# The last half steps of a product-key expert layer scattered by quarters, the input products of the experts moved to other steps, and small activations added on ScalarE

### Which function is being tuned?

```python
x  = layernorm(x + attn(x))             # x: (4, 1024, 128); attn is a gated linear scan
# product-key experts, on x as 4096 tokens of 128:
xn  = batch_norm(x) * gamma + beta
q   = xn @ w_q.T                         # 2 x 8 heads x 128
sim = einsum('bpnhd,hkpd->bpnhk', q, keys)       # 32 keys for each of two halves
s, i = top_k(sim, 8)
scores, pk = top_k(sx[..., :, None] + sy[..., None, :], 8)   # 8 of 64 sums
idx  = take_along_axis(ix * 32 + iy, pk)          # 8 experts of 1024, per head
o    = einsum('bnd,bnhkd->bnhk', x, key_in[idx])
o    = gelu(o) * softmax(scores)
y    = einsum('bnhk,bnhkd->bnd', o, key_out[idx])
out  = layernorm(x + y)
```

### What was edited?

- The inputs' products and Gelus of the eight token chunks are made at steps 1, 2, 3, 5, 7, 9, 11 and 13 in place of 1, 3, 5, ..., 15. The ring of Gelu results grows from 4 to 6 steps. The first two of the eight rounds of the first chunk's products run ahead of the loop.
- On ScalarE a one-column Gelu is put ahead of the copies of the similarities in the steps of a Gelu group, and a one-column Exp just ahead of the first evacuation of P, of the next step.
- The loops end at step 15. The last step's picking, weights (now on VectorE) and one-hot rows stand in a new order on every engine.
- The last three half steps are scattered by quarters: one matmul of 32 columns gives the high and the low part side by side, not summed. ScalarE copies the low part, and VectorE adds the high one (`both_parts`) and multiplies with the Gelu results.

```diff
--- before.py
+++ after.py
@@ -42,6 +42,8 @@
...
     NI, NJ = 64, 16
+    GL = 6
+    GELU_STEP = (1, 2) + tuple(range(3, NS - 2, 2))
     JR = NJ // 2
...
@@ -127,7 +130,7 @@
...
         at_gl = at_pn + 3 * AW
-        gl = arena[:, at_gl:at_gl + 4 * AW].rearrange("p (u j w) -> p u j w", u=4, j=NJ)
+        gl = arena[:, at_gl:at_gl + GL * AW].rearrange("p (u j w) -> p u j w", u=GL, j=NJ)
         zf = nat[:, 0:CH, :]
...
@@ -162,9 +165,20 @@
...
             wk_done whi_done wlo_done conv_done lists_mm lists_evac hoty_done hot_done
-            p_mm p_evac g_mm gelu_done a_done a_tail y2_mm zf_done st2_done mv2_done sd2 rstd2_done nmr2_done
+            p_mm p_evac g_mm gelu_done a_done q_mm low_out sum_done a_tail y2_mm zf_done st2_done mv2_done sd2 rstd2_done nmr2_done
             out_done stored""".split()
         s = {n: sem(n) for n in names}
+        LAST = 2 * NS - 3
+        quarter_base = (0, 4, 2)
+        def quarter(u, part):
+            m, hf, b = (LAST + u // 2) // 2, (LAST + u // 2) % 2, u % 2
+            at = slice(32 * hf + 16 * b, 32 * hf + 16 * b + 16)
+            sums = psum[:, quarter_base[u % 3] * 512:(quarter_base[u % 3] + 2) * 512].rearrange(
+                "p (t g w j) -> p w j t g", t=2, g=16, w=2)
+            return sums[:, part], pn[:, m % 3].rearrange("p j (t g) -> p j t g", t=2)[:, :, :, at]
 
...
@@ -292,21 +306,25 @@
...
                     js = slice(4 * r, 4 * r + 4)
-                    pool.tensor_tensor(gl[:, m % 4, js], pn[:, m % 3, js], gl[:, m % 4, js],
+                    pool.tensor_tensor(gl[:, m % GL, js], pn[:, m % 3, js], gl[:, m % GL, js],
                                        ALU.mult).then_inc(s["a_done"], 1)
 
-            for m in range(NS + 1):
-                if m < NS:
-                    candidate_sums(m)
+            for m in range(NS):
+                candidate_sums(m)
                 if m >= 1:
...
                     weigh(m - 3)
-                if m == NS:
-                    weigh(NS - 2)
-                if m < NS:
-                    candidate_codes(m)
-                    over_eighth(m)
+                candidate_codes(m)
+                over_eighth(m)
+            weigh(NS - 3)
+            pool.wait_ge(s["hot_done"], 2 * NS)
+            pool.wait_ge(s["p_evac"], LAST)
+            for r in range(4):
+                js = slice(4 * r, 4 * r + 4)
+                a = gl[:, (NS - 2) % GL, js].rearrange("p j (t g) -> p j t g", t=2)[:, :, :, 0:32]
+                pool.tensor_tensor(a, pn[:, (NS - 2) % 3, js].rearrange("p j (t g) -> p j t g", t=2)[:, :, :, 0:32], a,
+                                   ALU.mult).then_inc(s["a_done"], 1)
 
...
         def _(act):
@@ -436,12 +454,12 @@
...
             def gelus(q):
-                wait(act, "y2_mm", q * 2 - 2)
+                wait(act, "y2_mm", q * 2 - 4)
                 for r in range(JR):
                     if r == 2:
-                        signs(2 * q + 1)
+                        signs(GELU_STEP[q])
                     wait(act, "g_mm", q * JR + (r + 1))
-                    act.activation(gl[:, (2 * q) % 4:(2 * q) % 4 + 2, 2 * r:2 * r + 2, :].rearrange("p m j w -> p j m w"),
+                    act.activation(gl[:, (2 * q) % GL:(2 * q) % GL + 2, 2 * r:2 * r + 2, :].rearrange("p m j w -> p j m w"),
                                    b_g[r % 2].rearrange("p (j m w) -> p j m w", j=2, m=2), ACT.Gelu).then_inc(
...
@@ -476,36 +494,51 @@
...
             normed(1)
-            for m in range(NS + 1):
+            for m in range(NS):
                 if m >= 1:
                     high_copied(m - 1)
+                if m - 1 in GELU_STEP:
+                    act.activation(unused[:, NCH + m // 2:NCH + m // 2 + 1], eps[:, 0:1], ACT.Exp)
                 if m >= 2:
                     p_out(m - 2, 0)
-                if m < NS:
-                    exps(m)
+                exps(m)
                 if m >= 1:
                     convert(m - 1)
-                if m < NS:
-                    low_halves(m)
+                low_halves(m)
                 if m >= 1:
...
                     p_out(m - 2, 1)
+                if m in GELU_STEP:
+                    q = GELU_STEP.index(m)
+                    act.activation(unused[:, q:q + 1], eps[:, 0:1], ACT.Gelu)
                 if m + 1 < NS:
...
                     normed(m + 2)
-                if m % 2 and m < NS:
-                    gelus(m // 2)
+                if m in GELU_STEP:
+                    gelus(GELU_STEP.index(m))
+                if m == NS - 1:
+                    signs(m)
                 if m >= 5 and m % 2:
                     spread2(m // 2 - 2)
-                if m < NS and m % 2 == 0:
+                if m < NS - 1 and m not in GELU_STEP:
                     signs(m)
...
                     norm_out(m // 2 - 3)
+            high_copied(NS - 1)
+            convert(NS - 1)
+            lists_out(NS - 1)
+            p_out(NS - 2, 0)
+            for u in range(6):
+                act.wait_ge(s["q_mm"], u + 1)
+                act.wait_ge(s["a_done"], (NS - 4 if u < 2 else NS - 3) * 4)
+                low, p = quarter(u, 1)
+                act.activation(p, low, ACT.Copy, scale=1.0 / W_SCALE).then_inc(s["low_out"], 1)
+                if u == 2:
+                    norm_out(NCH - 3)
             spread2(NCH - 2)
-            p_out(NS - 1, 0)
-            p_out(NS - 1, 1)
             norm_out(NCH - 2)
...
@@ -681,7 +714,10 @@
...
                                   spread(1, NJ), ALU.is_equal).then_inc(s["hoty_done"], 1)
-                wait(dve, "p_mm", m * 2 - 1 + hf)
+                if m * 2 + hf == 2 * NS - 1:
+                    dve.wait_ge(s["q_mm"], 2)
+                else:
+                    wait(dve, "p_mm", m * 2 - 1 + hf)
                 dve.tensor_tensor(hotx[:, at], iota[:, 0:NI].unsqueeze(1).to_broadcast([P, 32, NI, 2]),
...
@@ -697,6 +733,8 @@
...
                                   ALU.add).then_inc(s["zf_done"], 1)
+            def stats(q):
                 wait(dve, "zf_done", q + 1)
...
@@ -713,23 +751,47 @@
...
 
-            for m in range(NS + 1):
-                if m < NS:
-                    greatest(m)
+            def weights_here(m):
+                dve.wait_ge(s["zinv_done"], m + 1)
+                dve.scalar_tensor_tensor(out=wk[:, :, :], in0=exk[:, :, :], scalar=W_SCALE,
+                                         in1=zinv[:, :].unsqueeze(2).to_broadcast([P, RH, TOPK]), op0=ALU.mult,
+                                         op1=ALU.mult).then_inc(s["wk_done"], 1)
+                dve.wait_ge(s["lists_mm"], m)
+                dve.wait_ge(s["wk_done"], m + 1)
+                flat = wk[:, :, :].rearrange("p h k -> p (h k)")
+                dve.tensor_copy(lists[:, 2, :], flat).then_inc(s["whi_done"], 1)
+                dve.wait_ge(s["whi_done"], m + 1)
+                dve.tensor_tensor(lists[:, 3, :], flat, lists[:, 2, :], ALU.subtract).then_inc(s["wlo_done"], 1)
+            for m in range(NS):
+                greatest(m)
                 if m >= 1:
...
                     sums_and_codes(m - 1)
-                if m < NS:
-                    indices(m)
-                    top_sums(m)
-                if m >= 1:
+                indices(m)
+                top_sums(m)
+                if 1 <= m < NS - 1:
                     hots_of(m - 1, 0)
...
                         residual(m // 2 - 2)
+                        stats(m // 2 - 2)
                     if m >= 6 and m % 2 == 0:
...
                     hots_of(m - 1, 1)
+            dve.wait_ge(s["lists_evac"], NS - 1)
+            residual(NCH - 3)
+            hots_of(NS - 2, 0)
+            stats(NCH - 3)
+            pack(NS - 1)
+            pick(NS - 1)
+            sums_and_codes(NS - 1)
+            weights_here(NS - 1)
+            hots_of(NS - 2, 1)
+            hots_of(NS - 1, 0)
+            scales(NCH - 3)
+            hots_of(NS - 1, 1)
 
             def last_residual(u):
...
@@ -754,16 +816,27 @@
...
 
+            def both_parts(h):
+                m, hf = (LAST + h) // 2, (LAST + h) % 2
+                for b in range(2):
+                    u = 2 * h + b
+                    dve.wait_ge(s["low_out"], u + 1)
+                    high, p = quarter(u, 0)
+                    dve.scalar_tensor_tensor(out=p, in0=high, scalar=1.0 / W_SCALE, in1=p, op0=ALU.mult,
+                                             op1=ALU.add).then_inc(s["sum_done"], 1)
+                dve.wait_ge(s["sum_done"], 2 * h + 2)
+                at = slice(32 * hf, 32 * hf + 32)
+                a = gl[:, m % GL].rearrange("p j (t g) -> p j t g", t=2)[:, :, :, at]
+                dve.tensor_tensor(a, pn[:, m % 3].rearrange("p j (t g) -> p j t g", t=2)[:, :, :, at], a,
+                                  ALU.mult).then_inc(s["a_tail"], 1)
+            dve.wait_ge(s["gelu_done"], NCH * JR)
+            both_parts(0)
             residual(NCH - 2)
-            dve.wait_ge(s["gelu_done"], NCH * JR)
```

(80 more changed lines are left out.)

### What does the profiler show before the change?

The page is one execution under the profiler, slowest core; times in us unless marked ns, Lnnn a source line. Parts: engine busy times, 40 slices in busy tenths (PEclk is TensorE's granted clock), DMA queues, the critical chain, the costliest instruction groups (busy, mean ns, idle before and its releaser), DMA issues.

```text
span 500.6 us, 24184 instructions
## 1 busy us (share of the span) xinstructions
PE 364.9 (73%) x10097; PEld 266.1 (53%) x10097; DVE 429.3 (86%) x2691; ACT 243.7 (49%) x398; POOL 255.0 (51%) x345
## 2 busy tenths in 40 slices
PE   5979855266738787787877778778787778778755
PEld 3445542024433657375647554665467366737745
DVE  2457986999999889999999999999999999994922
ACT  2897664346324533563474437353654572344222
POOL 1023350552549465658747473769294938474600
PEclk9989956668556887887797679867987887878769
DMA  8800000000000000000000000000000000000001
GB/s 237 187 1 1 1 1 0 2 0 5 3 4 3 3 4 5 3 3 7 26 1 5 25 5 2 5 25 4 3 5 27 2 5 4 26 1 5 25 5 44
DMA packets 7662, 8.96 MB, mean 18 GB/s; under 512 B 896, under 2 KB 6912, under 8 KB 7424
## 3 DMA queue, kind: packets, MB, share of 16 engines
q1 hardware_dynamic: 6976, 7.34, 5.4%
q10 hardware_dynamic: 576, 0.07, 0.1%
HBM read 5.31 MB, written 2.10 MB: 15 GB/s over the span
## 4 chain that ended last, share of the span: by engine, by line
PE 39%; DVE 22%; issue 13%; POOL 10%; ACT 3%; ACTq 0%; DVEq 0%; POOLq 0%
PE psum L904 15%; PE psum L880 11%; PE psum L891 7%; PE psum L860 5%; DVE vals L625 4%; POOL arena L295 4%; DVE picked L658 3%; DVE idx L633 3%; DVE arena L689 3%; DVE arena L685 2%; POOL ixf L258 2%; DVE arena L682 2%; POOL code L263 1%; DVE top L639 1%; ACT arena L444 1%
## 5 line engine op out<-in xcount | busy, mean ns | idle before, releaser
L880 PE MATMUL psum<-arena 64*64 64x16 f16 x8192 | 93.6, 180 | 69.2 <-issue 60.9
L880 PEld LDWEIGHTS psum<-arena 64*64 64x64 f16 x8192 | 85.8, 116 | 87.7 <-issue 77.3
L904 PE MATMUL psum<-ko,arena 64*128 64x128 f32 x1024 | 90.4, 354 | 3.3 <-issue 3.3
L904 PEld LDWEIGHTS psum<-ko,arena 64*128 64x128 f32 x1024 | 87.0, 265 | 4.2 <-issue 3.8
L633 DVE FIND_INDEX8 idx<-vals,sims 128x8 uint32<-128x32 f32 x512 | 82.6, 186 | 0.0
L295 POOL TENSOR_TENSOR arena<-arena 128x512 f32<-128x512 f32 x60 | 77.3, 1318 | 4.8 <-ACT arena L436 4.8
L891 PE MATMUL psum<-x1T,trn 128*64 128x256 f32 x512 | 66.3, 412 | 13.8 <-ACT arena L444 13.7
L685 DVE TENSOR_TENSOR arena<-iota,listsT 128x4096 f16<-128x4096 f16 x32 | 76.3, 2385 | 0.0
L436 ACT ACTIVATE arena<-psum 128x1024 f32<-128x1024 f32 x32 | 32.6, 1018 | 67.8 <-PE psum L880 67.8
L891 PEld LDWEIGHTS psum<-x1T,trn 128*64 128x64 f32 x512 | 35.5, 148 | 51.5 <-ACT arena L444 25.8
L243 POOL TENSOR_TENSOR cand<-vals 128x128 f32<-128x128 f32 x16 | 9.4, 588 | 95.5 <-DVE vals L625 95.5
(11 more groups left out here) (118 smaller groups left out, 573.7 us busy)
## 6 DMA issues: line engine op xcount, KB each, us to landing
x<-in_L_attn_x_dram SPq DMA_DIRECT2D x8, 256.0 KB, 5.7
out_dram<-nat SPq DMA_DIRECT2D x7, 256.0 KB, 2.2
ko<-in_L_ffn_key_out_dram SPq DMA_DIRECT2D x2, 512.0 KB, 8.7
nat<-in_L_ffn_key_in_dram SPq DMA_DIRECT2D x2, 256.0 KB, 9.2
nat<-in_L_ffn_keys_dram SPq DMA_DIRECT2D x2, 128.0 KB, 5.6
out_dram<-nat SPq DMA_DIRECT2D x2, 128.0 KB, 1.7
nat<-in_L_attn_W_delta_dram SPq DMA_DIRECT2D x1, 64.0 KB, 2.9
nat<-in_L_attn_W_in_dram SPq DMA_DIRECT2D x1, 64.0 KB, 2.8
```

The lines of the kernel that those rows point to most:

```text
L880: end = pe.matmul(psum[64 * e:64 * e + 64, at:at + NJ], hotx[rows, g, :, e], hotw[rows, part, g, :, e], start=(part == 0), stop=(part == 1))
L904: end = pe.matmul(y2[:, e, m % 2] if m < NS - 1 else y_last[:, e], gl[rows, m % 4, j, :], ko[rows, j, :], start=(j == 0), stop=(j == NJ - 1))
```

### How long did it take before?

| what | before |
|---|---|
| time, median of 3 runs (lowest to highest) | 505.71 us (503.04 to 506.76) |
| the profiled execution: time, span of its core | 502.43 us, 500.6 us |
| mean granted clock of PE, share of full speed | 0.788 |
| busy: PE, VectorE (DVE) | 73%, 86% |
| busy: ScalarE (ACT), GpSimd (POOL) | 49%, 51% |
| chain that ended last, by engine | PE 39%, VectorE 22%, issue 13%, POOL 10% |
| VectorE waiting in the tail for evacuated P (L765) | 9.9 us in 2 waits |
| VectorE waiting for turned lists (L682), in all | 8.7 us in 5 waits |

### What did the forecast say?

VectorE was taken to bound the loop and the hot rows until 468, then PE: 468 + 7 + 9.2 + 5.1 = 489.3 in place of 500.6 us. Likeliest 494 us, 8 in 10 between 489 and 499.

### Did it help?

Change in run time: -2.8%.

The changed kernel takes 491.19 us (median of 4 runs, 487.75 to 492.01) against 504.73 us (median of 4, 503.04 to 506.76) for the kernel before: a ratio of 0.9717, 95% interval 0.9655 to 0.978, 13.5 us less. Every ratio is formed from the fast executions alone, so it can differ from the quotient of the two medians beside it. The profiled execution has a span of 490.0 us where it had 500.6, at a mean granted clock of 0.781 of full speed (0.788 before). The chain that ended last has moved: VectorE now holds 43% of it and PE 24%, where it was 22% and 39%.

A forecast was written before the change was run, and what follows sets the result against it.

The forecast's parts named there:

- The loop: Sixteen-step loop: VectorE sets the pace, so earlier products, deeper Gelu ring and small activations bring little; given 1 us.
- The hole in VectorE: Last step: new order fills VectorE's 5.40 us idle, so hot rows end near 468 instead of 473.15, 5 us sooner.
- From where PE binds: After the hot rows, from 468: PE sets the time; two half scatters take 3.5 us each where 6.2 us went.
- The rest of the sum: After 468: 7 us for two halves, 9.2 output products, 5.1 residual, norm and store; VectorE's sums hidden but about 1 us.
- The fear: End: six exposed ScalarE, VectorE, PE rounds, 2 us each; loop: table loads, 10 us; 516 us; over 1% slower: 0.04.

### Why was the prediction right in its sum and wrong in a share?

**The main cause.** The gain comes from the end of the program, and most of it from making a half scatter with 128 matmuls in place of 256. With the two parts accumulated again (256 narrow matmuls a half, all else as changed) the kernel took 498.96 us, 7.8 us more than the changed one's 491.19. With each of the wide matmuls made twice, so that only their number differs, it took 498.67 us. The second cause is that the last step's lists are turned sooner, at 454.56 in place of 461.63. Part of that is the last group of input products, which no longer stands in the last step: put back, 495.17 us, 4.0 us more; moved alone in the kernel before, 497.08 us, 1.0% or about 5 us less. Part of it may be VectorE's new order: with the second half of step 14's hot rows put back ahead of the last picking the kernel took 492.06 us, 0.9 us more, which these runs don't tell apart from nothing, although in the trace, counted from the last step's maxima, the lists are turned 3.5 us and the output products of step 13 begin 2.9 us later. The small activations give nothing that shows (491.09 us without them). The undoings of 7.8, 4.0, 0.9 and -0.1 us add up to 12.6, near the measured 13.5 us, but they need not add up, and the four runs of one kernel spread over 1.3 to 5.8 us. The changed kernel was not timed beside these undoings; the one without the small activations was, and against its 491.09 us the first three are 7.9, 4.1 and 1.0. Not undone were the making of the last weights on VectorE and PE's new order around the last lists.

**The loop.** It was forecast to give about 1 us, since VectorE is busy 24.66 of 25 us in it. The last step's maxima start at 426.74 where they started at 427.09. But in kernels that are the same up to this mark it lies at 425.44 (the parts accumulated) and at 428.07 (the hot rows ahead of the picking), so the traces show that the loop gives little and can't show whether it gives 1 us.

**The hole in VectorE.** The forecast gave 5 us to the hot rows of the last step, which were to end near 468 in place of 473.15, as VectorE's new order fills its idle 5.40 us. They end at 467.37, but this is not what the end of the program waited for. About half of the 5.40 us came from PE, which had the input products from 440.5 to 451.9, then a half scatter and 64 output products, before it could turn the lists at 461.63. With the input products moved alone PE turned them at 458.15 and VectorE's wait was 2.92 us; the last hot row then ended at 472.61, 0.5 us sooner than before, and still the span was 5.2 us shorter.

**From where PE binds.** The forecast let the hot rows bind until 468 and PE from there on, and so counted two half scatters, 5.4 us saved. That step failed. In the kernel before, the chain that ended last runs over PE from 448.20 to the last output products, but for one copy of ScalarE of 1.0 us; in the changed kernel VectorE hands over to PE when the last lists are turned, at 454.56, and the chain leaves PE once more, from 469.06 to 473.89. So the second half scatter of step 14 is on the chain as well. With 128 matmuls it took 4.0 us; with 256 it took 5.7 in the kernel before, 7.7 with the parts accumulated and 5.1 with the matmuls made twice. Three halves count, worth 7.8 us by the medians, not two worth 5.4. The changed kernel's first half scatter of the last step starts at 468.32, when the output products are done; its own hot rows were there at 463.15, and those of the half after it at 467.37. That PE's chain and the hot rows arrive within 1.0 us of each other is a coincidence, and only for that reason did a sum that starts at 468 come out.

**The rest of the sum.** Two halves were put at 7 us and took 6.5, with the one wait of 1.76 us for VectorE's sum, which had been put at about 1 us. The last output products were put at 9.2 us and took 10.0, at a granted clock of 0.73 of full speed where it had been 0.80. The sum of 489.3 us stands against a measured span of 490.0. The likeliest time was set at 494 us, above this sum, and the measured 491.19 us lies between the two.

**The fear.** Rounds of ScalarE, VectorE and PE, exposed one after the other, cost one wait of 1.76 us, not the six of 2 us that would have made the kernel slower. Three pairs of banks let PE run ahead; no run shows what fewer would cost. The sum came late in the one case because VectorE had a residual and its statistics, begun at 471.25, ahead of it. The wait is not constant either: in the kernel without the small activations PE waited twice for these sums, 5.3 us in all.

### What carries over to other kernels?

Where small matmuls form a chain, count instructions and the gaps between them before columns: two parts that share a weight tile can lie side by side in one matmul and be summed on an engine that has time. Look at what an in-order engine still has in its queue ahead of a short step that another engine waits for; here about half of the idle time that VectorE showed came from work that stood in PE's queue. And follow each engine's own chain back to where it last waited: a sum that starts from the engine with the visible hole can come out right while the other engine sets the time.

### What did the runs show of the hardware?

Matmuls of 16 and of 32 columns cost PE the same: 180 of them, spread over four 64x64 tiles of the array, took 1.71 us with 16 columns and 1.73 us with 32, some 9.6 ns each, both at the full granted clock. The Trainium skill, page "TensorE: Matmul & The Clock Gate", section "Wait — 56ns, not 53.3ns?", states a floor of about 25 ns from start to start however few the columns are. The traces agree in that 16 and 32 columns cost the same, but show less per matmul here, where successive matmuls go to four tiles.

Gaps of issue of 1.6 to 2.6 us recur in these rows of matmuls. Where the matmuls follow each other at 10 to 15 ns, the gaps lie 127 or 128 matmuls apart (groups of 127 and 128 between them in both kernels with 256 a half), which with their weight loads makes some 256 instructions. So more matmuls bring more gaps: two halves of 256 had three such gaps (6.1 us with 16 columns, 6.2 us with 32), two halves of 128 had one of 1.79 us. With the matmuls themselves they make up most of what the shorter scatters save. What makes PE pause there was not tried.

A table load on ScalarE took 1283 ns on average in every group of them, wherever it stood, which is the length that the Trainium skill gives on the page "ScalarE: Activation LUTs", section "What ACT_TABLE_LOAD costs". Moving eight loads of Exp's and eight of Gelu's table ahead changed no median here, where ScalarE is busy only 15.64 of 25 us of the loop.
